# Windowed attention on 8 cores: fp32 matmuls in place of three fp16 terms for the attention output

## The diff under test

The transposed probabilities (probs) and the folded values (folded_v, vw) are kept in fp32, each copied out of PSUM once and not split. Each product of the output is one fp32 matmul instead of three fp16 ones: 16 in a step instead of 48. VectorE's two subtractions go; of the copy of the folded values ScalarE keeps the four heads that it took first, and VectorE takes the other two. The bytes that the six DMAs move stay the same. The probabilities wait on ScalarE's copy alone. (The semaphore v_p is dropped from its list; that hunk is left out.)

```diff
@@ -122,12 +122,12 @@
         kh_a, kl_a, k_b = (pair(n, [128, NK, WB], F16) for n in ("kh_a", "kl_a", "k_b"))
         kv16 = pair("kv16_", [128, 2, KV], F16)
         folded_k = pair("folded_k", [128, HEADS, 2, KEYS])
-        folded_v = pair("folded_v", [128, HEADS, 2, C], F16)
-        vw = pair("vw", [HK, WB, 2, C], F16, count=3)
+        folded_v = pair("folded_v", [128, HEADS, C])
+        vw = pair("vw", [HK, WB, C], count=3)
         scores = pair("scores", [128, WH, HEADS, NK])
         top = sb("top", [128, WH * HEADS], BF16)
         total, inverse = (sb(n, [128, WH * HEADS]) for n in ("total", "inverse"))
-        ph, pl = (pair(n, [HK, TOK], F16) for n in ("ph", "pl"))
+        probs = pair("probs", [HK, TOK])
 
 
         wkv32, wkv16 = sb("wkv32", [128, 2, KV]), sb("wkv16", [128, 4, KV], F16)
@@ -213,7 +213,8 @@
             def spread_values(n):
 
                 k = n % 3
-                sp.wait_ge(v_fv, 2 * n + 2)
+                sp.wait_ge(a_fv, n + 1)
+                sp.wait_ge(v_fv, n + 1)
                 if n >= 3:
                     sp.wait_ge(p_av, n - 2)
                 for slot, h in enumerate(KEY_SLOTS):
@@ -443,11 +444,12 @@
                 nc.vector.scalar_tensor_tensor(kv16[n % 2][:, 1], acc(P_K, KV), 1.0 / UP, kv16[n % 2][:, 0],
                                                ALU.mult, ALU.subtract).then_inc(v_kv, 1)
 
-            def low_folded_values(n):
-                t = folded_v[n % 2]
-                for part, (heads, view) in enumerate(folded_value_views()):
-                    dve.wait_ge(a_fv, 2 * n + part + 1)
-                    nc.vector.tensor_tensor(t[:, heads, 1], view, t[:, heads, 0], ALU.subtract).then_inc(v_fv, 1)
+            def move_late_values(n):
+                dve.wait_ge(p_fv, n + 1)
+                if n >= 2:
+                    dve.wait_ge(s_vw[(n - 2) % 3], 16 * HEADS * ((n - 2) // 3 + 1))
+                heads, view = folded_value_views()[1]
+                nc.vector.tensor_copy(folded_v[n % 2][:, heads], view).then_inc(v_fv, 1)
 
             def pool_keys(n):
 
@@ -481,11 +483,6 @@
                     dve.wait_ge(g_probs, n)
                 nc.vector.reciprocal(inverse[:], total[:]).then_inc(v_inv, 1)
 
-            def low_probs(n):
-                dve.wait_ge(a_p, n + 1)
-                nc.vector.tensor_tensor(pl[n % 2][:], acc(P_T, TOK, slice(0, HK)), ph[n % 2][:],
-                                        ALU.subtract).then_inc(v_p, 1)
-
             def add_input(n):
                 k = n % SLOTS
                 dve.wait_ge(p_av, n + 1)
@@ -497,8 +494,6 @@
                     add_input(j - 3)
                 if inside(j):
                     maxima(j)
-                if inside(j - 2):
-                    low_probs(j - 2)
                 if inside(j + 4):
                     pool_keys(j + 4)
                 if inside(j + 2):
@@ -507,7 +502,7 @@
                     totals(j)
                     invert_totals(j)
                 if inside(j + 1):
-                    low_folded_values(j + 1)
+                    move_late_values(j + 1)
 
         @block.scalar
         def _(act):
@@ -550,12 +545,12 @@
                     last = nc.scalar.activation(to, given, ACT.Copy)
                 last.then_inc(a_fk, 1)
 
-            def high_folded_values(n):
+            def move_early_values(n):
                 act.wait_ge(p_fv, n + 1)
                 if n >= 2:
                     act.wait_ge(s_vw[(n - 2) % 3], 16 * HEADS * ((n - 2) // 3 + 1))
-                for heads, view in folded_value_views():
-                    nc.scalar.activation(folded_v[n % 2][:, heads, 0], view, ACT.Copy).then_inc(a_fv, 1)
+                heads, view = folded_value_views()[0]
+                nc.scalar.activation(folded_v[n % 2][:, heads], view, ACT.Copy).then_inc(a_fv, 1)
 
             def exps(n):
                 act.wait_ge(p_sub, n + 1)
@@ -564,15 +559,15 @@
                 nc.scalar.activation(scores[n % 2][:].rearrange("p g h n -> p (g h n)"), acc(P_S, WH * HK), ACT.Exp,
                                      scale=SCALE / UP).then_inc(a_exp, 1)
 
-            def high_probs(n):
+            def move_probs(n):
                 act.wait_ge(p_t, n + 1)
                 if n >= 2:
                     act.wait_ge(p_av, n - 1)
-                nc.scalar.activation(ph[n % 2][:], acc(P_T, TOK, slice(0, HK)), ACT.Copy).then_inc(a_p, 1)
+                nc.scalar.activation(probs[n % 2][:], acc(P_T, TOK, slice(0, HK)), ACT.Copy).then_inc(a_p, 1)
 
             for j in range(-3, STEPS + 2):
                 if inside(j - 2):
-                    high_probs(j - 2)
+                    move_probs(j - 2)
                 if inside(j + 3):
                     high_keys(j + 3)
                 if inside(j + 1):
@@ -582,7 +577,7 @@
                 if inside(j + 2):
                     high_keys_values(j + 2)
                 if inside(j + 1):
-                    high_folded_values(j + 1)
+                    move_early_values(j + 1)
 
         @block.tensor
         def _(pe):
@@ -628,7 +623,8 @@
                 kv = kv16[n % 2]
                 pe.wait_ge(v_kv, n + 1)
                 if n:
-                    pe.wait_ge(v_fv, 2 * n)
+                    pe.wait_ge(a_fv, n)
+                    pe.wait_ge(v_fv, n)
                 for turn in TURNS:
                     for part in range(2):
                         for step, (sw, sk) in enumerate(terms):
@@ -690,7 +686,7 @@
             def transpose_probs(n):
                 pe.wait_ge(g_probs, n + 1)
                 if n:
-                    pe.wait_ge(v_p, n)
+                    pe.wait_ge(a_p, n)
                 for g in range(WH):
                     last = nc.tensor.transpose(acc(P_T + 128 * g, 128, slice(0, HK)),
                                                scores[n % 2][:, g].rearrange("p h n -> p (h n)"), ident[:])
@@ -698,9 +694,9 @@
 
             def attend(n, part):
 
-                v, k = vw[n % 3], n % 2
+                v, p = vw[n % 3], probs[n % 2]
                 if part == 0:
-                    pe.wait_ge(v_p, n + 1)
+                    pe.wait_ge(a_p, n + 1)
                     pe.wait_ge(s_vw[n % 3], 16 * HEADS * (n // 3 + 1))
                     if n:
                         pe.wait_ge(v_y, n)
@@ -713,9 +709,8 @@
                         o = acc(P_O + NQ * g, NQ, slice(CB * half, CB * half + CB))
                         first = g == 0
                     cols = slice(0, CA) if part == 0 else slice(CA, C)
-                    for step, (s, t) in enumerate(((0, ph[k]), (1, ph[k]), (0, pl[k]))):
-                        at = 128 * g + NQ * half
-                        last = mm(o, v[:, w, s, cols], t[:, at:at + NQ], start=first and step == 0, stop=step == 2)
+                    at = 128 * g + NQ * half
+                    last = mm(o, v[:, w, cols], p[:, at:at + NQ], start=first, stop=True)
                 if part == 1:
                     last.then_inc(p_av, 1)
 
```

More of the change, by code:

```diff
@@ L184, in attention_kernel @@
         v_half, v_pool = sem("v_half"), sem("v_pool")
-        v_kv, v_fv, v_max, v_sum, v_inv, v_p, v_y = (
-            sem(n) for n in ("v_kv", "v_fv", "v_max", "v_sum", "v_inv", "v_p", "v_y"))
+        v_kv, v_fv, v_max, v_sum, v_inv, v_y = (
+            sem(n) for n in ("v_kv", "v_fv", "v_max", "v_sum", "v_inv", "v_y"))
         p_kv, p_fk, p_fv, p_s, p_sub, p_t, p_av = (
```

## The program it belongs to

```python
def _L0_conv_ref(x, Wq, bq, Wk, bk, Wv, bv, Wo, bo, rel_table):
    ...
    x = jnp.roll(x, (-SHIFT, -SHIFT), axis=(1, 2))
    xw = x.reshape(b, nh, WS, nw, WS, c).transpose(0, 1, 3, 2, 4, 5)
    xd = xw.reshape(b, nh, nw, DP, DR, DP, DR, c).max(axis=(4, 6))
    ...
    q = (xq @ Wq + bq).reshape(b, nh * nw, NQ, NHEAD, HD).transpose(3, 0, 1, 2, 4)
    k = (xd @ Wk + bk).reshape(b, nh * nw, NK, NHEAD, HD).transpose(3, 0, 1, 2, 4)
    v = (xd @ Wv + bv).reshape(b, nh * nw, NK, NHEAD, HD).transpose(3, 0, 1, 2, 4)
    attn = jnp.einsum('hbwpc,hbwqc->hbwpq', q * scale, k)
    ...
    attn = jnp.where(mask, -jnp.inf, attn)
    probs = jax.nn.softmax(attn, axis=-1)
    out = jnp.einsum('hbwpq,hbwqc->hbwpc', probs, v)
    out = out.transpose(1, 2, 3, 0, 4).reshape(b, nh * nw, NQ, NHEAD * HD)
    out = out @ Wo + bo
    ...
# x is (4, 256, 256, 192), 32 groups; windows of 64 queries and 16 keys, 6 heads of 32
x = x + _L0_conv_ref(_gn(x), ...)
```

## Baseline

| engine | busy us | share of the span |
|---|---|---|
| TensorE matmul (PE) | 413.9 | 65% |
| TensorE weight load (PEld) | 345.4 | 54% |
| VectorE (DVE) | 491.3 | 77% |
| ScalarE (ACT) | 285.8 | 45% |
| GpSimd (POOL) | 327.9 | 52% |

### Its profile

How to read it: one execution, slowest core, us unless ns; L and a number is a source line. 1 busy time by engine, 2 the same in 40 slices (tenths; PEclk the granted TensorE clock), 3 DMA queues, 4 the chain that set the end, 5 groups by cost and what they waited for, 6 DMA issues and landing times.

```text
span 636.6 us, 24502 instructions; the slowest of 8 cores (626.3 to 636.6 us)
## 1 busy us (share of the span) xinstructions
PE 413.9 (65%) x10156; PEld 345.4 (54%) x10156; DVE 491.3 (77%) x861; ACT 285.8 (45%) x578; POOL 327.9 (52%) x618
## 2 busy tenths in 40 slices
PE   0000000000458998988888999889999988979984
PEld 0000000000246887777776887777787777867864
DVE  2789978778736977878886888796897877968763
ACT  0000000000037675666655766665776656756641
POOL 6000000000287777668575677785876866868510
PEclk9999999999969998999998999998999999999986
DMA  8999999999106899779687799986887887878654
GB/s 263 338 344 345 332 335 347 343 345 334 51 1 151 193 220 221 179 200 212 181 212 183 191 214 221 197 226 180 199 230 206 210 212 200 214 203 193 161 139 137
DMA packets 81874, 141.02 MB, mean 222 GB/s; under 512 B 9570, under 2 KB 58980, under 8 KB 75620
## 3 DMA queue, kind: packets, MB, share of 16 engines
q1 hardware_dynamic: 80640, 138.45, 78.7%
q10 hardware_dynamic: 1124, 1.01, 0.7%
HBM read 76.50 MB, written 25.17 MB: 160 GB/s over the span
## 4 chain that ended last, share of the span: by engine, by line
PE 62%; DMA 18%; DVE 9%; issue 7%; POOL 1%; ACT 1%; SPq 1%; DVEq 0%; POOLq 0%; ACTq 0%
PE ps L592 58%; DMA stat_x<-stat_source 18%; DVE stats L417 5%; PE ps L695 5%; DVE part L421 1%; SPq L231 1%; ACT folded_k L550 0%; DVE x_buf L492 0%; DVE folded_v L450 0%; POOL z_b L300 0%; DVE pl L486 0%; POOL pooled_b L300 0%; POOL z_a L300 0%; ACT kv L543 0%; POOL pooled_a L300 0%
## 5 line engine op out<-in xcount | busy, mean ns | idle before, releaser
L550 ACT ACTIVATE folded_k<-ps 128x1024 f32<-128x1024 f32 (+1 forms) x128 | 96.8, 808 | 119.4 <-PE ps L592 119.4
L417 DVE BATCH_NORM_STATS2 stats<-stat_x 128x6 f32<-128x512 f32 x192 | 117.4, 676 | 34.0 <-DMA stat_x<-stat_source 33.4
L536 ACT ACTIVATE kh_a<-pooled_a 128x128 f16<-128x128 f32 x64 | 19.8, 310 | 190.6 <-POOL pooled_b L300 188.8
L592 PE MATMUL ps<-ph,vw 96*128 96x64 f16 (+1 forms) x2048 | 93.1, 199 | 2.7 <-DVE pl L486 1.7
L592 PEld LDWEIGHTS ps<-ph,vw 96*128 96x128 f16 (+1 forms) x2048 | 77.8, 107 | 26.4 <-issue 24.2
L450 DVE TENSOR_TENSOR folded_v<-ps,folded_v 128x768 f16<-128x768 f32 (+1 forms) x128 | 87.2, 723 | 5.7 <-ACT folded_v L558 5.7
L443 DVE SCALAR_TENSOR_TENSOR kv<-ps,kv 128x384 f16<-128x384 f32 x64 | 35.7, 558 | 68.9 <-ACT kv L543 68.9
L592 PE MATMUL ps<-pl,vw 96*128 96x64 f16 (+1 forms) x1024 | 86.9, 197 | 2.9 <-issue 2.9
L558 ACT ACTIVATE folded_v<-ps 128x768 f16<-128x768 f32 (+1 forms) x128 | 76.3, 648 | 14.3 <-PE ps L592 9.2
L344 POOL TENSOR_TENSOR rstd<-spread,power 128x2 f32<-128x2 f32 x1 | 0.7, 720 | 155.8 <-DVE spread L433 155.8
L592 PE MATMUL ps<-part,same_group 128*128 128x1 f32 x2 | 0.6, 362 | 122.0 <-DVE part L421 122.0
(11 more groups left out here) (103 smaller groups left out, 1070.7 us busy)
## 6 DMA issues: line engine op xcount, KB each, us to landing
stat_x<-stat_source SPq DMA_DIRECT2D x48, 1024.0 KB, 22.0
vw<-folded_v SPq DMA_DIRECT2D x384, 96.0 KB, 3.8
x_buf<-x SPq DMA_DIRECT2D x64, 384.0 KB, 6.2
y<-x_buf SPq DMA_DIRECT2D x64, 384.0 KB, 4.3
wkv<-Wkv ACTq DMA_DIRECT2D x1, 384.0 KB, 12.8
wq<-Wqt ACTq DMA_DIRECT2D x1, 256.0 KB, 16.7
wo<-Wo ACTq DMA_DIRECT2D x1, 192.0 KB, 7.3
out_bias<-out_bias_hl ACTq DMA_DIRECT2D x8, 0.4 KB, 6.3
```

What stands on the lines that cost most here:

```text
L417: last = nc.vector.bn_stats(stats[:, i * (CHUNK // BN) + b, :], stat_x[k][:, BN * b:BN * b + BN])
L536: nc.scalar.activation(kh_a[k][:], pooled_a[k][:], ACT.Copy)
L550: last = nc.scalar.activation(to, given, ACT.Copy)
L592: return nc.tensor.matmul(o, left, right, start=start, stop=stop, skip_group_check=True)
```

## A guess before measuring

TensorE was taken to pace the kernel. Output matmuls saving 19 us in 64 steps and 7 us less of gaps made 26 us; a third was given back, leaving 17 us: 627 us, range 611 to 643.

## On the chip

Slower: a run takes 4.8% more time than it did.

The kernel with the change takes 670.72 us, the median of 4 runs (665.06 to 671.88), where the one before takes 642.69 us beside it. The ratio is 1.0481, with a 95% interval of 1.0427 to 1.0535: slower by 28 us. The profiled execution's slowest core, core 4, has a span of 669.0 us, 32.4 us over the 636.6 us of before.

A forecast was written before the change was run, and what follows sets the result against it.

The forecast's parts named there:

- What bounds the kernel: In the changed part, TensorE paces, busy 45.7 of 50 us; relief of VectorE and ScalarE counts nothing directly.
- The price of an fp32 matmul: Output matmuls of 64 channels: priced from fp32 scores at 29 ns each, 0.23 us a group, saving 0.17 us a step.
- Full-width fp32 weights: Output matmuls of 128 channels: 57 to 86 ns each, 0.58 us taken for the group, saving 0.13 us a step.
- The strongest way to the other side: Output matmuls of 128 channels: fp32 weight load takes some 130 ns, group 1.04 us, kernel 654 us; slower overall had 0.12.
- TensorE's gaps: TensorE's 35.1 us of unexplained standing in 33 gaps, read as instruction fetches; a fifth fewer matmuls saves 7 us.

## Looking back

### Why the prediction was wrong

The forecast was 627 us with 611 to 643 us as its range. Measured were 670.7 us, 4.8% slower than before. The main cause is the output matmuls of the first 128 channels: eight fp32 matmuls with 128 weight columns took 1.83 us a step where 0.58 us was forecast and 24 fp16 ones had taken 0.71 us, and with these matmuls alone back in fp16 the kernel took 625.3 us.

- **What bounds the kernel.** As far as the runs can tell this held. It was said that TensorE paces the steps and that VectorE's relief counts nothing directly. With part 0 (the 128 channels of the output) on three fp16 matmuls again and all else as after the change, putting VectorE's subtractions (on four of the six heads, and on the probabilities) and TensorE's wait for them back filled VectorE to 491.1 us as before and moved the time from 625.3 to 627.7 us, while the intervals of the two against the kernel before, 0.953 to 0.978 and 0.973 to 0.982, overlap.
- **The price of an fp32 matmul.** Here the step failed. The row of the fp32 scores said 16 matmuls of 96 columns in 0.69 us, and they were priced at 43 ns each. But the source has 8 of them there: each fp32 matmul is two records, so one costs 86 ns, and that in alternating column halves. Carried over by columns, the 8 matmuls of part 1 (64 output channels) should take 8 x 86 x 64/96 = 0.46 us and not the forecast 0.23; they took 0.51 us, and had taken 0.40 us in fp16. That is 32 ns a record, about the 34 ns that a record of part 0 (the first 128 channels) took when its weights were split into two column halves of 64 in alternating order, so the loads may set the pace here too; no run tested it. The Trainium skill, in "FP8 and Floating Point Precision" under "TensorE Precision Notes", says that true fp32 takes four passes through the array. An estimate by that for 96 columns at 2.4 GHz is 160 ns a matmul. The trace has 86 ns for each score matmul in alternating halves; if two are at work at a time, which is an estimate and not shown for these matmuls, that is 172 ns for each and fits.
- **Full-width fp32 weights.** This is the main cause of the slowdown, and the term of the sum that missed by most. For part 0 the forecast took 57 to 86 ns a matmul, by moving or loading, 0.46 to 0.69 us in all, and counted 0.58 us, a saving of 0.13 us. It took 1.83 us, 229 ns a matmul, against 0.71 us for the 24 fp16 ones. It is the weight loads: with half of the moving columns the group took 1.81 us, and with two matmuls of 64 weight columns in place of each of 128, one column half after the other, a record took 57 ns in place of 114. The Trainium skill, in "TensorE: Matmul & The Clock Gate" under "LDWEIGHTS (loading the stationary operand)", puts a load at the number of columns over 1.2 in ns, by which an estimate is 107 ns for 128 columns and 53 ns for 64; the trace agrees within 8%, with 114 and 57. The same page, under "Weight-path perf modes — Fast Weight Load (FWL) and DoubleRow", has the fast load only for 128 weights that are not fp32. The fp16 part 0 is in line with that, with a load and its matmul every 30 ns (0.71 us for 24). With part 0 alone in fp16 the kernel took 625.3 us and not 670.7; with part 0 in fp32, but in alternating halves of 64 weight columns, 638.6 us.
- **The strongest way to the other side.** The forecast named the right mechanism, the fp32 load of 128 weight columns, but gave it no more than a side chance, and sized it at 130 ns a matmul, for which it had no row, and at 0.16 us a step, 654 us in all. The two loads of a matmul take 229 ns, and the undisturbed step grew by 1.17 us, from 6.01 to 7.18 us.
- **TensorE's gaps.** They were read as fetches of its instructions, and 7 us less was forecast for a fifth fewer matmuls. The fall was far larger, from 35.1 to 2.1 us, though the records fell only by a tenth, from 10156 to 9132, since an fp32 matmul is two of them. The pace did it: the kernel before with 70 us of useless matmuls added took only 22 us longer, and the share of its gaps in the chain fell from 9.4% to 2.1%. Fewer records are not needed for it: with part 0 as 16 matmuls of 64 weight columns, one half after the other, TensorE had 10156 records as before and a step of 7.19 us, and its gaps were 1.3% of the chain. The vanished gaps, and the lower clock behind them, are why 74 us of added time in the undisturbed steps showed as 28 us. That the gaps are instruction fetches is argued and not shown. The longest ones lie inside a group of matmuls in which the program has no wait. But the instruction queue moved 81 packets both in the kernel before and in the one with the halves one after the other, which has hardly a gap.

What stays open is what makes the gaps; no run changed the DMA load beside them. And the kernel with part 0 in fp16 on constant tiles is about 15 us faster than the one before, also with VectorE's work put back. Its undisturbed step is not shorter, 6.10 us for 6.01, so the gain lies in the gaps: TensorE's waits for nothing that the profile shows are 22.9 us between 200 and 600 us (21.9 with VectorE's work put back) where the kernel before has 33.8. The kernel with part 0 in fp16 differs from the one before in ScalarE's shorter copy, in part 1, in which tiles part 0 reads, and in 9644 records for 10156. No run told these apart.

### What to carry to other kernels

Before three fp16 matmuls are traded for one fp32 matmul, set the weight loads beside the moving columns: with 64 moving columns and 128 weight columns the fp32 form took 229 ns where three fp16 ones took 89, and two column halves in alternating order brought it to 135. When a row is used as a price, its count has to be held against the source, as one matmul can be two records. And where the pacing engine has gaps that nothing in the profile explains, work that is added to it or taken from it shows at less than its length: here 1.17 us more in an undisturbed step became 0.51 us in the mean one.

### What the runs showed of the hardware

- fp32 matmuls with 128 weight columns take 114 ns a record, whether they move 64 or 32 columns; with 64 weight columns it is 57 ns, and with alternating column halves 34 ns (1.08 us for 32 records).
- TensorE's gaps fell as its step grew longer, with no fewer records: 10156 records had gaps of 9.4% of the chain at 6.01 us a step, 4.3% at 6.45 us and 1.3% at 7.19 us. VectorE's load was lower in the last two, but with all of it in place and 10476 records they were 2.1% at 7.06 us.
- A gap of 2.15 us in TensorE was followed by 3.94 us at a mean granted clock of 0.60. In the kernel that moves half of the columns the clock also fell with no gap ahead, to 0.79 over a stretch of 8.00 us, and the kernel took 685.6 us where the one with all of the columns took 670.7 us: less moving, and a longer time.
